# TensorE's loop made two periods long in place of six, with the last two periods inside it

**Profiler page.** One profiled execution on the slowest core, in us unless ns is written; L12 is line 12 of the kernel. 1 busy time (PEld: TensorE's weight loads), 2 busy tenths in 40 slices (PEclk: granted clock), 3 DMA queues, 4 the chain that ended last, 5 costly groups with the idle time before them and its releaser, 6 DMA issues.

```text
span 1031.2 us, 16294 instructions
## 1 busy us (share of the span) xinstructions
PE 1019.8 (99%) x4740; PEld 339.3 (33%) x4740; DVE 925.4 (90%) x520; ACT 738.7 (72%) x1244; POOL 890.6 (86%) x229
## 2 busy tenths in 40 slices
PE   9999999999999999999899999999999999999998
PEld 3333333333333333333233333333333333333332
DVE  6898998999989998998888999899898998989986
ACT  1777777777877768768487776876877867777772
POOL 6999979789797897978869789797888979799695
PEclk9999999999999999999999999999999999999999
DMA  9999295694938949298582894929859197792500
GB/s 264 268 255 266 62 232 120 160 216 107 233 91 194 219 100 234 60 215 199 138 194 65 192 219 104 234 58 218 195 134 234 47 215 177 164 218 64 124 1 9
DMA packets 70719, 167.45 MB, mean 162 GB/s; under 512 B 29280, under 2 KB 29536, under 8 KB 70624
## 3 DMA queue, kind: packets, MB, share of 16 engines
q1 hardware_dynamic: 68800, 162.13, 67.2%
q10 hardware_dynamic: 1824, 4.20, 1.4%
HBM read 164.69 MB, written 9.96 MB: 169 GB/s over the span
## 4 chain that ended last, share of the span: by engine, by line
PE 93%; DVE 2%; DMA 2%; issue 2%; SPq 1%; POOL 0%; DVEq 0%; ACT 0%; POOLq 0%
PE acc L762 66%; PE last_two L762 26%; DVE zv L491 2%; DMA x0rot<-x_twice 2%; PE acc L794 1%; POOL zp L410 0%; SPq L251 0%; DMA x_twice<-xt 0%; SPq L273 0%; SPq L286 0%; SPq L244 0%; DVE sums L455 0%; ACT act_sb L590 0%; DVEq L489 0%; DVE kept L508 0%
## 5 line engine op out<-in xcount | busy, mean ns | idle before, releaser
L410 POOL TENSOR_TENSOR zp<-x0rot,half 128x2048 f32<-128x2048 f32 x192 | 871.3, 4571 | 124.9 <-ACT half L605 116.6
L491 DVE TENSOR_TENSOR zv<-x0rot,xk 128x2048 f32<-128x2048 f32 x316 | 709.2, 2280 | 79.0 <-ACT xk L605 60.7
L762 PE MATMUL acc<-zv,w_sb 128*64 128x512 f32 x2160 | 575.1, 595 | 5.7 <-issue 4.0
L762 PE MATMUL acc<-zp,w_sb 128*64 128x512 f32 x1152 | 353.8, 592 | 0.0
L605 ACT COPY half<-act_sb 32x512 f32<-32x512 f32 x504 | 310.5, 616 | 9.4 <-issue 2.3
L762 PEld LDWEIGHTS acc<-zv,w_sb 128*64 128x64 f32 x2160 | 179.4, 137 | 375.9 <-issue 343.2
L605 ACT COPY xk<-act_sb 32x512 f32<-32x512 f32 x504 | 292.6, 581 | 6.4
L762 PE MATMUL last_two<-zv,w_sb 128*64 128x512 f32 x880 | 226.9, 592 | 0.0
L491 DVE TENSOR_TENSOR zv<-x0rot,last_two 128x2048 f32<-128x2048 f32 x64 | 146.0, 2281 | 3.6 <-PE acc L762 3.6
L762 PEld LDWEIGHTS acc<-zp,w_sb 128*64 128x64 f32 x1152 | 108.0, 137 | 109.3 <-issue 107.0
L590 ACT ACTIVATE act_sb<-acc 128x512 f32<-128x512 f32 x58 | 34.6, 597 | 145.2 <-PE acc L762 110.2
(11 more groups left out here) (39 smaller groups left out, 104.6 us busy)
## 6 DMA issues: line engine op xcount, KB each, us to landing
x0rot<-x_twice SPq DMA_DIRECT2D x374, 256.0 KB, 7.8
x0rot<-x_twice SPq DMA_DIRECT2D x250, 128.0 KB, 8.3
x0rep<-xt SPq DMA_DIRECT2D x124, 128.0 KB, 2.8
x_twice<-xt SPq DMA_DIRECT2D x64, 128.0 KB, 10.5
xj<-xt SPq DMA_DIRECT2D x60, 64.0 KB, 3.3
x0rot<-x_twice ACTq DMA_DIRECT2D x10, 256.0 KB, 11.0
out<-rows SPq DMA_DIRECT2D x124, 12.0 KB, 6.7
w_sb<-w SPq DMA_DIRECT2D x2, 512.0 KB, 15.4
```

The lines of the kernel that those rows point to most:

```text
L410: i = nc.gpsimd.tensor_tensor(zp[:, z % NZP].rearrange("p a c -> p (a c)").rearrange("p (a c) -> p a c", a=na), x0rot[:, slot, a0:a0 + na, ...
L491: i = nc.vector.tensor_tensor(zv[:, z % NZV].rearrange("p a c -> p (a c)").rearrange("p (a c) -> p a c", a=na), x0rot[:, slot, a:a + na, c ...
L762: last = [nc.tensor.matmul(out[K * blk:K * blk + K, :], lhsT, rhs[blk], start=first, stop=end) for blk in range(2)]
```

**Timings so far.**

| | before |
|---|---|
| median of 3 runs | 1031.5 us (1030.98 to 1031.89) |
| the profiled execution's own time | 1032.99 us |
| its span | 1031.2 us |
| TensorE matmuls busy | 1019.8 us, 99% of the span, 4740 instructions |
| VectorE busy | 925.4 us, 90% |
| GpSimd busy | 890.6 us, 86% |
| ScalarE busy | 738.7 us, 72% |
| TensorE's share of the chain that ended last | 93% |
| granted TensorE clock | 9 tenths or more in all 40 slices, mean 0.998 |
| instruction transfers | 41 packets with 0.67 MB on q8, 54 with 0.44 MB on q14 |

**Reference program.**

```python
B, M, D = (2048, 32, 16)
x0 = embeddings                    # (2048, 32, 16) float32
xk = x0
outs = []
for W in (W0, W1, W2):             # (32, 32, 64), (32, 64, 64), (32, 64, 64)
    xk = relu(einsum('bmd,bhd,mhk->bkd', x0, xk, W))
    outs.append(sum(xk, axis=2))
y = concatenate(outs, axis=1)      # (2048, 192)
```

**Modification.** TensorE's loop goes over two periods in seven trips (2 and 3, 4 and 5, and so on to 14 and 15) in place of six periods in two trips, and the written-out periods 14 and 15 go. `When` takes the trip's length, so that TensorE's counts come out of its own loop variable. The loops of the other engines stay as they are.

```diff
 class When:
-    def __init__(self, tc, u=None):
-        self.tc, self.u = tc, u
+    def __init__(self, tc, u=None, trip=PER_TRIP):
+        self.tc, self.u, self.trip = tc, u, trip
 
     def n(self, per_period, const):
         v = per_period * self.tc + const
-        return v if self.u is None else self.u * (per_period * PER_TRIP) + v
+        return v if self.u is None else self.u * (per_period * self.trip) + v
 
     def visits(self, per_visit, const):
         v = per_visit * (self.tc // 2) + const
-        return v if self.u is None else self.u * (per_visit * PER_TRIP // 2) + v
+        return v if self.u is None else self.u * (per_visit * self.trip // 2) + v
 
     def back(self, periods):
-        return When(self.tc - periods, self.u)
+        return When(self.tc - periods, self.u, self.trip)
...
             period(When(1))
-            with pe.Fori(0, TRIPS) as u:
-                for j in range(PER_TRIP):
-                    period(When(2 + j, u))
-            for t in range(2 + TRIPS * PER_TRIP, NPERIOD):
-                period(When(t))
+            with pe.Fori(0, (NPERIOD - 2) // 2) as u:
+                for j in range(2):
+                    period(When(2 + j, u, 2))
             stage(When(NPERIOD), 1)
```

**Forecast.** The prediction took TensorE to bound the kernel from the first big stage on; 1031.5 us plus five more jumps back at 6.6 us gave 1064.5, lowered to 1063 us, between 1054 and 1069 us 8 times in 10.

**After the run.** New time over old: 0.9964, so close to no change.

The kernel became 0.4% faster, not slower: 1026.91 us (median of 6 runs, 1026.05 to 1027.36) against 1030.62 us (6 runs) before. The ratio is 0.9964, with a 95% interval of 0.9951 to 0.9976. The change was forecast to cost 31.5 us and gave 3.7 us.

What follows compares the result with a forecast made beforehand.

Steps and rivals of the forecast that it cites:

- TensorE bounds the kernel, and what stops it adds one for one: From the first big stage to the end: TensorE busy 125.27 of 125.43 us per two periods, no slack to regain stalls.
- The 6.6 us at the start of period 8 are the price of the one jump back: Stretch holding period 8's start: 132.04 us in place of 125.43, the excess read as fetching instructions anew after the jump.
- Every jump back pays it, so five more cost 33 us: TensorE's loop: seven trips have six jumps back where two trips had one, adding 5 x 6.6 us.
- Falling through at the loop's end is free: Leaving TensorE's loop, before at the start of period 14: 16 matmuls took 3.60 us without a gap, so no cost.
- The old jump may be dearer because other engines jump at the same time: Period 8: three other compute engines' jumps may slow the fetch, now at one of six jumps; hence 1063, not 1064.5 us.
- The strongest way to the other side: TensorE's shorter body stays close or is fetched ahead: six jumps free, 6.6 us saved, 1024.9 us; faster by over 0.2%: 0.04.

**Why the prediction was wrong.**

The main cause of the measured outcome: a loop body of 80.5 KB stays within TensorE's reach between trips, so its six jumps back cost nothing, while the old body of about 241 KB had to be fetched again at its one jump, which cost 6.6 us in the trace and 3.7 us between the medians. At 80.5 KB TensorE's instruction queue (q8) had 10 transfers in place of 41, none of them between the first trip's end and the last's. With the body padded to 92.8 KB by instructions that do nothing the kernel took 1026.84 us, with it padded to 101.0 KB 1074.91 us.

- *TensorE bounds the kernel, and what stops it adds one for one.* Right. The spans differ by 7.0 us, of which the one stalled stretch gives 6.6.
- *The 6.6 us at the start of period 8 are the price of the one jump back.* Right. Without any loop the kernel took 1026.51 us beside 1032.49 us on the same chip, and with a loop over four periods the two jumps cost 4.0 and 5.9 us in the trace, and (1037.02 - 1026.51) / 2 = 5.3 us each by the medians. That the instructions behind the jump have to be fetched anew fits too: q8 had a transfer inside the gap. But 6.6 us isn't one thing. The gap itself was 4.02 us; 2.4 us came from the 16 matmuls around it, 5.99 us in place of 3.60, with a granted clock of 0.61 in the mean over the last 11, partly the lower level of 1.2 GHz. With the loop over four periods the gap of 3.20 us left the clock at 2.4 GHz and that jump cost 4.0 us; the one of 3.90 us was followed by a clock of 0.66, and that jump cost 5.9 us. So the price varies from run to run: the kernel before took 1028.95 to 1034.49 us in its 27 timed runs over all chips, 2 to 8 us over the 1026.5 to 1026.9 us of the kernels without a stall.
- *Every jump back pays it, so five more cost 33 us.* This is the step that failed: "five more, all at the same place of an even period", each at 6.6 us because "the instructions behind it have to be fetched anew". It took a price measured with one body for the price of a jump. The change also cut the body to a third, and the price depends on that. The stretches with a jump took 125.42 or 125.43 us in place of about 132.
- *Falling through at the loop's end is free.* Right, as the run without a loop shows.
- *The old jump may be dearer because other engines jump at the same time.* Not borne out. With a loop over four periods the jumps fell elsewhere and still stalled. With the body of 101.0 KB the jump at period 8 cost 133.73 - 125.43 = 8.3 us, and the other five 8.7 us in the mean.
- *The strongest way to the other side: a short body stays close at hand, and the time is 1024.9 us.* This is what happened, and it was given a chance of 4%. Its time was 2 us too low, as it took the trace's 6.6 us off the median, where the stall in the timed runs was smaller; off the profiled execution's own 1032.99 us it would have been 1026.4 us.

What would have shown it beforehand is a count: the page before had 41 transfers of 16 KB on one instruction queue, 0.67 MB for 16 periods, or 42 KB a period. Two periods are then some 84 KB against 250 KB for six, and the open question was how much stays, not only how often it jumps. The Trainium skill, "Runtime: NRT & Kernel Launch", section "Instruction fetch mechanics", gives 128 KiB (131 KB) for TensorE, between the two. By that figure, as an estimate, the body of two periods would have been expected to stay. The same section also calls the memory two cache lines with no benefit from locality, which would have spoken for the forecast; the measurement decides against it, as a body of 80.5 KB ran seven trips on one fetch of its instructions.

**What to carry to other kernels.**

Before counting jumps, work out the bytes of the loop's body on the engine that bounds the kernel, and read from its instruction queue whether the body is fetched once or in every trip. Here six jumps in a body that stays cost nothing, each jump in a body that doesn't stay cost 4 to 10 us (on an engine that bounds the kernel), and the stream of 619 KB with no jump cost nothing either. So between "short enough" and "written out" lies the worst choice: a loop over four periods (1037.02 us) was slower than over two, over six, or none.

**What the runs showed of the hardware.**

- The limit for TensorE lay between 92.8 and 101.0 KB of loop body, here with 16 KB transfers. That is below the 131 KB (128 KiB) that the Trainium skill, "Runtime: NRT & Kernel Launch", section "Instruction fetch mechanics", gives for TensorE's whole instruction memory; for a loop body the measurement decides. Why isn't settled: blocks fetched ahead of the loop's end would take room too, and how many blocks of 16 KB a body touches depends on where it starts. Neither was varied.
- A jump that misses had two transfers on q8 and not one. Before the change they began near 502.1 and 507.6 us, the second inside the gap from 506.65 to 510.67 us; with a loop over four periods near 377.3 and 382.6 us, and 632.1 and 637.8 us. Each time 5 matmuls ran between the jump and the gap. My reading, not tested, is that the loop starts shortly before the end of a 16 KB block, so that two blocks have to come one behind the other; another start might halve the stall. The code ahead of the loop was the same in all these kernels, and in all that stalled the gap came behind the same 5 matmuls.
- What a missed jump costs is more than its wait. Behind the gap of 4.02 us before the change the granted clock read 0.61 over 11 matmuls, so TensorE ran part of them at 1.2 GHz, and they took 4.49 us; behind a gap of 3.20 us, with a loop over four periods, it stayed at 1.00 and they took 2.79 us. The length of that gap alone doesn't decide: with the body of 101.0 KB one of 3.21 us, with another of 1.54 us shortly ahead of it, was followed by 11 matmuls in 4.49 us.
- The padded body of 101.0 KB paid 8.7 us a jump in the mean of the trace, where the kernel before paid 6.6 us. The difference of 2.1 us is a further gap ahead of the 5 matmuls, of 1.5 to 2.4 us and 2.1 us in the mean, which the kernel before and the one with a loop over four periods didn't have. q8 had three transfers at such a jump, at period 8 near 521.6, 521.9 and 527.9 us. Whether the third is what makes the further gap isn't shown.
- Up to 320 semaphore increments in 125 us of TensorE's stream (five behind eight or sixteen matmuls) cost nothing within a trip; with 1024 they came to some 42 ns each and bound the engine.
